# SyncE's row copies for the stacked scores: a group's first query head sent on the queries' own semaphore, its keys on the keys' one

**Profiler page.** One profiled execution on the slowest core, in us unless ns is written; L12 is line 12 of the kernel. 1 busy time (PEld: TensorE's weight loads), 2 busy tenths in 40 slices (PEclk: granted clock), 3 DMA queues, 4 the chain that ended last, 5 costly groups with the idle time before them and its releaser, 6 DMA issues.

```text
span 2822.6 us, 51040 instructions
## 1 busy us (share of the span) xinstructions
PE 2715.6 (96%) x15264; PEld 2113.2 (75%) x15264; DVE 1786.9 (63%) x3848; ACT 2010.3 (71%) x3482; POOL 368.3 (13%) x481
## 2 busy tenths in 40 slices
PE   7999999999999999999999999989999999999999
PEld 5677777777767777677777776757888888888887
DVE  6666656666566665665656656576666676676663
ACT  5878778777777777777878778765556555665553
POOL 1011111111111111111111111011100011001100
PEclk9999999999999999999999999989999999999999
DMA  5233323333242333333333324242233322323231
GB/s 161 77 101 95 103 67 105 91 99 98 72 119 79 96 93 82 108 89 94 95 95 96 104 69 113 78 139 101 90 125 118 115 89 97 141 104 104 89 138 42
DMA packets 140040, 280.13 MB, mean 99 GB/s; under 512 B 37280, under 2 KB 38816, under 8 KB 139792
## 3 DMA queue, kind: packets, MB, share of 16 engines
q1 hardware_dynamic: 117840, 207.04, 24.4%
q0 software_dynamic: 22080, 71.86, 8.4%
HBM read 144.55 MB, written 33.55 MB: 63 GB/s over the span
## 4 chain that ended last, share of the span: by engine, by line
PE 84%; DVE 5%; issue 4%; ACT 3%; DMA 2%; SPq 2%; DVEq 0%; POOL 0%; ACTq 0%; POOLq 0%
PE f_lin L992 30%; PE a_lin L453 22%; PE a_psT L418 13%; PE a_psC L431 8%; PE a_psS L408 7%; DMA a_k_stack<-a_k_st_lo 2%; DVE a_prob L619 2%; ACT a_prob L546 1%; PE a_lin L441 1%; ACT a_pT L559 1%; PE a_lin L490 1%; PE f_lin L999 1%; SPq L278 1%; DVE a_k_st_lo L635 1%; SPq L279 1%
## 5 line engine op out<-in xcount | busy, mean ns | idle before, releaser
L619 DVE CUSTOM_DVE_ANT_0 a_prob<-a_psS,a_maskb 128x512 f32<-128x512 f32 x1024 | 666.2, 688 | 658.2 <-PE a_psS L408 628.2
L546 ACT ACTIVATE a_prob<-a_prob,a_nbias 128x512 f32<-128x512 f32 x1024 | 732.0, 718 | 121.9 <-DVE a_nbias L619 108.1
L418 PE MATMUL a_psT<-a_ident,a_prob 128*128 128x128 f32 x4096 | 543.0, 276 | 57.3 <-ACT a_pT L559 44.9
L559 ACT ACTIVATE a_pT<-a_psT 128x1024 f32<-128x1024 f32 x505 | 516.8, 1023 | 105.4 <-PE a_psT L418 101.3
L418 PEld LDWEIGHTS a_psT<-a_ident,a_prob 128*128 128x128 f32 x4096 | 471.3, 142 | 136.9 <-ACT a_pT L559 72.4
L408 PE MATMUL a_psS<-a_k_stack,a_q_stack 96*128 96x512 f32 x1024 | 374.6, 444 | 19.5 <-DMA a_k_stack<-a_k_st_lo 10.7
L431 PE MATMUL a_psC<-a_pT,a_v 128*32 128x512 f32 x2048 | 237.1, 604 | 6.0 <-ACT a_pT L559 4.8
L992 PE MATMUL f_lin<-f_hT_hi,f_w_hi 128*128 128x512 f32 x512 | 204.6, 400 | 0.2 <-issue 0.2
L992 PE MATMUL f_lin<-f_xnT_hi,f_w_hi 128*128 128x512 f32 x512 | 199.3, 389 | 1.5 <-DVE a_spare L646 1.5
L992 PE MATMUL f_lin<-f_hT_lo,f_w_hi 128*128 128x512 f32 x512 | 200.5, 392 | 0.0
L992 PE MATMUL f_lin<-f_hT_hi,f_w_lo 128*128 128x512 f32 x512 | 200.4, 391 | 0.0
(11 more groups left out here) (158 smaller groups left out, 4732.0 us busy)
## 6 DMA issues: line engine op xcount, KB each, us to landing
f_raw<-in_L_ffn_W SPq DMA_DIRECT2D x128, 512.0 KB, 5.2
a_q_stack<-a_q_st_hi SPq DMA_DIRECT2D x512, 64.0 KB, 2.0
a_k_stack<-a_k_st_hi SPq DMA_DIRECT2D x512, 64.0 KB, 2.0
a_tile<-in_x POOLq DMA_DIRECT2D x92, 256.0 KB, 4.1
a_q_stack<-a_q_st_lo SPq DMA_DIRECT2D x256, 64.0 KB, 2.0
a_k_stack<-a_k_st_lo SPq DMA_DIRECT2D x256, 64.0 KB, 2.0
f_base<-x SPq DMA_DIRECT2D x16, 1024.0 KB, 5.5
out<-f_base SPq DMA_DIRECT2D x64, 256.0 KB, 2.0
```

What stands on the lines that cost most here:

```text
L418: mm = nc.tensor.transpose(psT[:, qt % 2, kt * P:(kt + 1) * P], prob[:, qt, kt * P:(kt + 1) * P], ident[:])
L546: nc.scalar.activation(prob[:, qt], prob[:, qt], ACT.Exp, bias=nbias[:, h % 2, qt:qt + 1], scale=-1.0, accum_out=rsum[:, qt, h:h + 1]).the ...
L559: nc.scalar.activation(out, psT[:].rearrange("p q (k c) -> p q k c", k=TT), ACT.Copy).then_inc(t_evac, 1)
L619: nc.vector.tensor_tensor_reduce(prob[:, qt], psS[:, qt % 2], maskb[:, qt], -SCALE, 3e38, ALU.add, ALU.min, nbias[:, h % 2, qt:qt + 1]).th ...
```

**Starting point.**

| | us |
|---|---|
| median of 3 runs | 2818.99 |
| lowest and highest | 2815.9, 2821.32 |
| the profiled execution's time | 2824.16 |
| its span | 2822.6 |
| TensorE busy in it | 2715.6 (96%) |
| ScalarE busy | 2010.3 (71%) |
| VectorE busy | 1786.9 (63%) |
| its mean granted TensorE clock | 0.988 of full speed |
| chain that ended last | PE 84%, DVE 5%, issue 4%, ACT 3%, DMA 2%, SyncE's DMA issues 2% |

**Task.**

```python
# x, ctx: (16, 512, 512) float32; 16 heads of 32 features; mask over the keys
xn = layernorm(x)
q = split_heads(xn @ Wq + bq); k = split_heads(ctx @ Wk + bk); v = split_heads(ctx @ Wv + bv)
scores = einsum('bhqd,bhkd->bhqk', q, k) / sqrt(32)
scores = where(mask, -1e15, scores)
attn = softmax(scores)
a = einsum('bhqk,bhkd->bhqd', attn, v)          # heads joined again
x = x + tanh(g_xattn) * (a @ Wo + bo)
# then, for each of the 16 samples:
x = x + tanh(g_ffn) * feed_forward(layernorm(x))  # its expert chosen by a small router
```

**Patch.** SyncE's four helpers and loop bodies are written anew; no other engine's program is touched. Before, for every head, SyncE waited for the group's keys (`qk_evac` at the keys' count) and for the free slice, and then issued six copies, a query one and a key one by turns. After, for a group, it waits for the queries, issues the three query copies of head 0, waits for the keys, issues the three key copies of head 0, and then for heads 1 to 3 waits for the slice and issues three query and three key copies. The number, the size and the semaphores of the copies are as they were. The first group of the first sample had this order for head 0 already (`first_heads`).

```diff
+        EARLY = 1
             def stack_rows(stack, from_halves, order, j):      # unchanged
                 for b in range(BLK):
                     sp.dma_start(stack[b * HD:(b + 1) * HD, j].bitcast(F32),
                                  from_halves[order[b]][j * HD:(j + 1) * HD].bitcast(F32)).then_inc(stacked[j], 16)
-            def first_heads():
-                sp.wait_ge(qk_evac, n_qk(0, 0, 0))
-                stack_rows(q_stack, q_st, Q_HALF, 0)
-                sp.wait_ge(qk_evac, n_qk(0, 0, 1))
-                stack_rows(k_stack, k_st, K_HALF, 0)
-
-            def stack_head(n, g, j):
-
+            def used(n, g, j):
+                wait_apart(sp, s_full, n_tile(n, G * g + j, TT - 1) - G * TT)
+
+            def stack_group(n, g):
+                wait_apart(sp, qk_evac, n_qk(n, g, 0))
+                for j in range(EARLY):
+                    used(n, g, j)
+                    stack_rows(q_stack, q_st, Q_HALF, j)
                 wait_apart(sp, qk_evac, n_qk(n, g, 1))
-                before = n_tile(n, G * g + j, TT - 1) - G * TT
-                wait_apart(sp, s_full, before)
-                for b in range(BLK):
-                    rows = slice(b * HD, (b + 1) * HD)
-                    head = slice(j * HD, (j + 1) * HD)
-                    sp.dma_start(q_stack[rows, j].bitcast(F32), q_st[Q_HALF[b]][head].bitcast(F32)).then_inc(stacked[j], 16)
-                    sp.dma_start(k_stack[rows, j].bitcast(F32), k_st[K_HALF[b]][head].bitcast(F32)).then_inc(stacked[j], 16)
+                for j in range(G):
+                    used(n, g, j)
+                    if j >= EARLY:
+                        stack_rows(q_stack, q_st, Q_HALF, j)
+                    stack_rows(k_stack, k_st, K_HALF, j)
 
             def body(i, prev, cur, nxt):
                 for g in range(1, NG) if cur else ():
                     if not nxt and g == NG - 1:
                         opening(0)
-                    for j in range(G):
-                        stack_head(i, g, j)
-                if not cur and nxt:
-                    first_heads()
-                for j in range(0 if cur else 1, G) if nxt else ():
-                    stack_head(i + 1, 0, j)
+                    stack_group(i, g)
+                if nxt:
+                    stack_group(i + 1, 0)
                 if cur and not nxt:
                     opening(1)
```

**Forecast.** The prediction took TensorE to bound the attention, with the copies mattering only where it waits for them. From 2819 us it took 9 us for the waits and 3 us for the clock: 2807 us, range 2785 to 2818.

**After the run.** The kernel now needs 0.78% less time.

| | before | after |
|---|---|---|
| median, us | 2819.19 (4 runs) | 2797.11 (4 runs) |
| lowest to highest, us | 2815.9 to 2821.32 | 2794.83 to 2798.88 |
| profiled execution's time, us | 2824.16 | 2798.88 |
| its span, us | 2822.6 | 2797.3 |
| its mean granted TensorE clock | 0.988 | 0.994 |

The ratio is 0.9922, 95% interval 0.9905 to 0.9939: 22 us less.

A forecast was written before the change was run, and what follows sets the result against it.

The forecast's parts named there:

- the second term: Granted clock drop behind slot 24's wait: expected to stay in most samples; gone in two, 3 us gained.
- the only place where the copies matter: Group 3's first scores, slot 24: TensorE waits for copies there in nearly every sample, 14 waits, 10.7 us together.
- The keys land 1.9 us earlier, more than the longest wait: Slot 24: query copies sent two slots earlier bring keys some 1.9 us earlier; longest wait 1.2 us, so 10.7 us can go.
- the term in the sum: Slot 24's removed waits for key copies: about 9 us of 10.7 us expected at the end.
- 9 us of the wait reach the end: Behind slot 24's wait TensorE runs without a gap, so about 9 of the 10.7 us should be gained.
- The clock, 3 us for two samples: Behind slot 24's wait: the clock drop goes in two samples, about 1.7 us each, counted as 3 us.
- The ways to no gain: Slot 24's 0.6 us passes to ScalarE waits, or the clock drop moves and lasts longer: about 2818 us; same 0.24.
- The 2830 us named for one more low stretch in each sample: Attention: the clock drop moves, with one more low stretch per sample, up to 2830 us; slower 0.06.

**Why the direction was right and the second term too small.**

The main cause, in one sentence: at the first scores of group 3 (slot 24 of each sample) TensorE waited for the last key copy, 0.45 to 1.23 us in 14 samples, and in 9 of them ran the next 3.4 us at half its clock; sending the three query copies before the keys exist takes both away, and the time falls from 2819.19 to 2797.11 us.

- **Where it acts.** The prediction took slot 24 as the only place where the copies matter. Right: with the new order in group 3 alone the kernel took 2795.49 us, and with the new loop but all copies behind the keys 2819.89 us, against 2822.0 us of the kernel before in 15 more runs.
- **The keys land 1.9 us earlier, more than the longest wait.** The issue is right: the last key copy goes out 2.08 us after the start of the keys' lower write, before 4.04 us. The landing was sized too small: 3.5 us earlier (4.1 us after that start, before 7.55 us), since the copy itself takes 2.0 us where it took 3.51 us. It now goes out ahead of a load by GpSimd that it followed before. Either part alone is more than the longest wait of 1.23 us, so the term in the sum does not suffer. All 14 waits went, 10.7 us together. The prediction did not ask why the copy was slow: in the one sample of the kernel before where that load went out behind the sixth copy, the copy took 2.0 us and TensorE did not wait, with the old order in place.
- **9 us of the wait reach the end.** Right in size: a sample of the kernel before with the wait and no fall of the clock takes 114.33 us, one after the change 113.58 us. With 0.75 us in each of 14 samples that is 10.5 us.
- **The clock, 3 us for two samples.** This is the step that failed. The prediction saw the low clock (0.67 in the three microseconds from 923) and knew its price of 1.7 us a sample (1.65 us by the lengths of the samples, 115.98 against 114.33 us), but held that most of TensorE's idle time there is ScalarE's, so that the fall would stay in most samples. It stayed in none of those samples: 9 falls before, 0 after. 9 times 1.65 is 15 us, five times the 3 us counted. With 10.5 us for the waits this makes 25.4 us, and the two profiled spans differ by 25.3 us (2822.6 and 2797.3).
- **Is the clock a cause of its own, or only another face of the wait?** Of its own. With the copies as late as before and three matmuls put into the hole, 0.94 us from the start of the first to the end of the last, the kernel went from 2822.0 to 2808.81 us, with no fall in the middle samples. The same matmuls added to the kernel after cost 2.5 us, so they gain only by the clock. TensorE's 1.28 us of idle time for ScalarE just ahead was there all the while; it does not bring the clock down by itself.
- **The ways to no gain.** Neither came. ScalarE's waits are the same 67, with 44.9 and 44.7 us, and the low stretch did not move to another place of the attention. The 2830 us named for one more low stretch in each sample do not follow from the prediction's own price either: 14 times 1.7 us on 2818 us are 2842 us.
- **The total.** Forecast 2807 us, measured 2797.11 us, inside the range of 2785 to 2818 us, with nearly twice the gain (22 us for 12 us).

How exact the shares are: by the medians the clock is 13.2 us of the gain, by the ratio 10.7 us, by counting falls in one pair of profiles 15 us. Low stretches elsewhere differ between profiles too: the run with the three matmuls in the kernel before was 2.7 us ahead of the kernel before already when the second sample's mask was written, and had no low stretch at 81 us, where the other had one of 10.2 us. The number of falls differs between executions (9 in the profile of before, 6 in that of the variant with all copies behind the keys), and the times of the kernel before spread from 2813.0 to 2825.97 us, those of the kernel after from 2794.83 to 2798.88 us. That the falls make that spread is likely, but was not measured run by run. Why a sample with the wait falls or keeps its clock stays open: one sample had 0.45 us of wait and kept it, another had 0.60 us and fell, but a third had 0.96 us and kept it.

The Trainium skill, in "TensorE: Matmul & The Clock Gate", section "HAM oscillation — how this bites in real kernels", tells of a matmul loop that waits for its loads in every round, falls to the low clock each time, and pays half of the throttled time. The traces agree that the falls come back at the same wait, eight samples running here, though the waits of the page's loop are some 3 to 5 us and those here 0.60 to 1.23 us before a fall. They agree with the half as well: the nine low stretches of 3.41 us at this wait are 30.7 us, an estimate of 15.4 us by that page's rule, beside 15 us by the lengths of the samples.

**What to carry to other kernels.**

When several copies must land for one consumer, issue those whose source is ready first, ahead of the wait for the late source: three issues of 0.6 us each taken out of the queue behind it were 1.96 us at the issue of the last copy. Look also at what else moves when that copy goes out: here it got ahead of a load by GpSimd, and that was 1.5 us more at the landing. Sending that load later might have removed the wait as well; this was not tried. When a granted clock below 1.00 follows a short wait that comes in every iteration, count the wait at its own length plus half of the low stretch; here that was 0.75 and 1.65 us. Whether removing one of several holes ends the fall cannot be read from the share of idle time, so fill that hole with harmless matmuls and measure, or widen the forecast by the full price.

**What the runs showed of the hardware.**

- A hole of 0.6 to 1.2 us can bring 3.4 us at half clock: it did in 9 of 14 samples of the kernel before, and in none from the second sample on where the hole was filled (two of these kept a wait of 0.57 and 0.70 us behind the added matmuls) or gone. In the sample shown TensorE was busy for 1.71 us in the 3 us ahead in both kernels; the clock fell in the one whose next stretch began with the hole.
- Three 128x512 matmuls added to TensorE, the busiest engine (96% busy), in 15 samples made the kernel 13.2 us faster by the medians, 10.7 us by the ratio.
- The copy that decided took 3.51 us from issue to landing (919.99 to 923.50), where the median of such copies is 2.0 us; GpSimd's loads of the next inputs were moving at the time, with a DMA share of 0.77. In 13 samples of the kernel before from the second on, two loads were on their way when that copy was issued, and it took 3.36 to 4.14 us; in one, no load went out until 0.46 us behind it, and it took 2.01 us. In the kernel after, where it goes out ahead of the load, it took 1.98 to 2.02 us from the third sample to the fifteenth. That the loads slow the copy fits all of these; the loads alone were not moved.
